# Second self attention of an eight-stage network: row maxima found by half groups, exact operands loaded earlier, and another order of products in a step

### Which function is being tuned?

```python
h = _layernorm(x, ln1_g, ln1_b)
qkv = h @ w_qkv + b_qkv
q, k, v = jnp.split(qkv, 3, axis=-1)
q = q.reshape(B, S, H, DK)
k = k.reshape(B, S, H, DK)
v = v.reshape(B, S, H, DK)
scores = jnp.einsum('bqhd,bkhd->bhqk', q, k) / np.sqrt(DK)
attn = jax.nn.softmax(scores, axis=-1)
o = jnp.einsum('bhqk,bkhd->bqhd', attn, v).reshape(B, S, D)
x = x + o @ w_o + b_o
# ... then a layer norm and a mixture of 8 experts, two for each row
```

### What was edited?

Maxima are made, turned and loaded by half groups (512 queries, 32 peaks) instead of whole groups, so there are 16 turns instead of 8, and 48 peaks instead of 80 run ahead of the loop. max_rows, part_max and max_parts shrink accordingly. For all units but the first four, both masked copies are made on ScalarE instead of one on VectorE and one on ScalarE. In DRAM the high and low parts of a head now lie side by side, so that a group's q and k come in 10 loads instead of 16 (the same bytes), and the first group is loaded as soon as the stores of the first eight units have landed, between the stores. The products that only kept TensorE running (keep_running) are gone. In a step the peaks stand one ahead of the first score, one ahead of the second, and two behind it, where they stood two and two ahead.

```diff
@@ -1640,8 +1640,10 @@
     GROUPS = B * H16 // QUAD
     STEPS = GROUPS * PER
     BANKS, SLOTS_OF_PROBS = 3, 3
-    PEAKS = BT * HALVES * QUAD
-    AHEAD = PEAKS + 16
+    PARTS = GROUPS * HALVES
+    PT = BT // HALVES
+    PEAKS = PT * HALVES * QUAD
+    AHEAD = PEAKS + PEAKS // 2
     PEAK, TURN, FOLD = "peak", "turn", "fold"
     QB = T // 512
 
@@ -1664,15 +1666,15 @@
 
 
     work_at = {t: [] for t in range(-1, STEPS + 1)}
-    for m in range(GROUPS * PEAKS):
-        g, s, x, i, tile = m // PEAKS, m % PEAKS // 8, m % 8 // 4, m % 4 // 2, m % 2
-        work_at[-1 if m < AHEAD else (m - AHEAD) // 4].append((PEAK, g, s, x, i, tile))
-    for g in range(GROUPS):
-        if g:
-            work_at[PER * (g - 1) + PER - (AHEAD - PEAKS) // 4].append((TURN, g))
+    for m in range(PARTS * PEAKS):
+        part, s, x, i, tile = m // PEAKS, m % PEAKS // 8, m % 8 // 4, m % 4 // 2, m % 2
+        work_at[-1 if m < AHEAD else (m - AHEAD) // 4].append((PEAK, part, s, x, i, tile))
+    for part in range(PARTS):
+        if part:
+            work_at[BT * part - (AHEAD - PEAKS) // 4].append((TURN, part))
         else:
             work_at[-1].insert(PEAKS + 4, (TURN, 0))
-    for part in range(GROUPS * HALVES):
+    for part in range(PARTS):
         work_at[min(BT * (part + 1) + 2, STEPS)].append((FOLD, part))
     number, count = {}, 0
     for t in range(-1, STEPS + 1):
@@ -1689,6 +1691,10 @@
         n = 1 + t % 2
         beside[UNITS + t], first = first[0:n], first[n:]
 
+    scalar_by = [0]
+    for j in range(UNITS):
+        scalar_by.append(scalar_by[-1] + (1 if j < FIRST_UNITS else 2))
+
     with Stage(nc, name) as st:
         w, bias, v_bias, loaded_w = given.w, given.bias, given.v_bias, given.loaded
         values = st.sb("values", [P, B * H16, BT, P // QUAD])
@@ -1696,12 +1702,12 @@
         k_narrow = st.sb("k_narrow", [P, 2, DC, T], BF16)
         q = st.sb("q", [P, 2, TILES, S], F32R)
         k = st.sb("k", [P, 2, TILES, S], F32R)
-        max_rows = st.sb("max_rows", [P, 2, TILES, S], F32R)
+        max_rows = st.sb("max_rows", [P, 2, 2, 512], F32R)
         ones2 = st.sb("ones2", [P, P], F32R)
         side, parity = st.sb("side", [P, 2]), st.sb("parity", [P, 2])
-        part_max = st.sb("part_max", [P, 2, QUAD, BT, HALVES])
-        minus_max = st.sb("minus_max", [P, QUAD * BT])
-        max_parts = st.sb("max_parts", [QUAD * BT, 2, P], F32R)
+        part_max = st.sb("part_max", [P, 2, QUAD, PT, HALVES])
+        minus_max = st.sb("minus_max", [P, QUAD * PT])
+        max_parts = st.sb("max_parts", [QUAD * PT, 2, P], F32R)
         probs = st.sb("probs", [P, SLOTS_OF_PROBS, 2, TILES, 512])
         flat = probs[:].rearrange("p n i r s -> p (n i r) s")
         WHOLES = 4
@@ -1727,59 +1733,62 @@
         minus_ready, max_high, max_ready = st.sem("minus_ready"), st.sem("max_high"), st.sem("max_ready")
         score_done, exp_done, value_done = st.sem("score_done"), st.sem("exp_done"), st.sem("value_done")
         sums_copied, rsum_done = st.sem("sums_copied"), st.sem("rsum_done")
-        rested = st.sem("rested")
         block = st.block()
-
-        BEFORE, EARLY = 10, 2
 
         def columns(m):
             return slice(m * 512, (m + 1) * 512)
 
         @block.sync
         def _(sp):
+            def load(g):
+                u = g % 2
+                if g >= 2:
+                    sp.wait_ge(score_done, 2 * PER * (g - 1))
+                for tile in range(TILES):
+                    of = head_of(g, 0, tile)
+                    both_q = q_dram[of:of + 2].rearrange("i l w s -> (l w) i s")
+                    both_k = k_dram[of:of + 2].rearrange("i l w s -> (l w) i s")
+                    row = SIDE * tile
+                    for dst, at, src in ((k, row, both_k), (q, row, both_q),
+                                         (k, row + 32, both_k[HD16:2 * HD16]), (k, row + 48, both_k[0:HD16]),
+                                         (q, row + 32, both_q)):
+                        sp.dma_start(dst[at:at + src.shape[0], u, :, :].bitcast(F32), src).then_inc(loaded[u], 16)
+
+            def load_max(part):
+                u = part % 2
+                sp.wait_ge(max_ready, part + 1)
+                if part >= 2:
+                    sp.wait_ge(score_done, 2 * BT * (part - 1))
+                for tile in range(TILES):
+                    for n in range(2):
+                        row = SIDE * tile + n
+                        sp.dma_start(max_rows[row:row + 1, u, :, :].rearrange("o i s -> o (i s)").bitcast(F32),
+                                     max_parts[2 * PT * tile:2 * PT * (tile + 1), n, :].bitcast(F32)
+                                     ).then_inc(max_loaded[u], 16)
+
             for j, (c, m) in enumerate(units):
                 dst = q_dram if c < DC else k_dram
                 b, x = m // (QB // B), (m % (QB // B)) * 512
                 n0 = b * H16 + (c % DC) * GH
                 for part, (src, ready, sent) in enumerate(((high, high_done, high_out), (low, low_done, low_out))):
                     sp.wait_ge(ready, j + 1)
-                    sp.dma_start(dst[part, n0:n0 + GH, :, x:x + 512].rearrange("h w s -> (h w) s"),
-                                 src[:, j % 2, :].bitcast(F32)).then_inc(sent[j % 2], 16)
+                    sp.dma_start(dst[n0:n0 + GH, part, :, x:x + 512], src[:, j % 2, :].bitcast(F32)
+                                 ).then_inc(sent[j % 2], 16)
+                if j == 2 * FIRST_UNITS - 1:
+                    for u in range(2):
+                        sp.wait_ge(high_out[u], 16 * FIRST_UNITS // 2)
+                        sp.wait_ge(low_out[u], 16 * FIRST_UNITS // 2)
+                    load(0)
+            load(1)
             for u in range(2):
                 sp.wait_ge(high_out[u], 16 * UNITS // 2)
                 sp.wait_ge(low_out[u], 16 * UNITS // 2)
-
-            def load(g):
-                u = g % 2
-                if g >= 2:
-                    sp.wait_ge(score_done, 2 * PER * (g - 1))
-                for n, (q_part, k_part) in enumerate(((0, 0), (0, 1), (1, 0), (1, 1))):
-                    for dst, src, part in ((q, q_dram, q_part), (k, k_dram, k_part)):
-                        for tile in range(TILES):
-                            row, of = SIDE * tile + n * HD16, head_of(g, 0, tile)
-                            sp.dma_start(dst[row:row + HD16, u, :, :].bitcast(F32),
-                                         src[part, of:of + 2, :, :].rearrange("i w s -> w i s")
-                                         ).then_inc(loaded[u], 16)
-
-            def load_max(g):
-                u = g % 2
-                sp.wait_ge(max_ready, g + 1)
-                for tile in range(TILES):
-                    for part in range(2):
-                        row = SIDE * tile + part
-                        sp.dma_start(max_rows[row:row + 1, u, :, :].rearrange("o i s -> o (i s)").bitcast(F32),
-                                     max_parts[2 * BT * tile:2 * BT * (tile + 1), part, :].bitcast(F32)
-                                     ).then_inc(max_loaded[u], 16)
-
-            load(0)
-            load(1)
-            load_max(0)
-            for g in range(1, GROUPS):
-                if g >= 2:
-                    load(g)
-                load_max(g)
-
-        LOADS, MAX_LOADS = 16, 4
+            for part in range(PARTS):
+                load_max(part)
+                if part and part % 2 == 0 and part // 2 + 1 < GROUPS:
+                    load(part // 2 + 1)
+
+        LOADS, MAX_LOADS = 10, 4
 
         @block.gpsimd
         def _(pool):
@@ -1817,16 +1826,16 @@
                 if used >= BANKS:
                     pe.wait_ge(shared_read, used - BANKS + 1)
                 if item[0] == PEAK:
-                    _, g, s, x, i, tile = item
-                    b, c, y = place(g)
+                    _, part, s, x, i, tile = item
+                    b, c, y = place(part // HALVES)
                     rows = slice(SIDE * tile, SIDE * (tile + 1))
-                    at = b * S + s * P
+                    at = b * S + part % HALVES * 512 + s * P
                     done = pe.matmul(bank, q_narrow[rows, y, c, at:at + P],
                                      k_narrow[rows, i, c, b * S + x * 512:b * S + (x + 1) * 512],
                                      start=True, stop=True, tile_position=(SIDE * tile, 0))
                 elif item[0] == TURN:
                     pe.wait_ge(minus_ready, item[1] + 1)
-                    done = pe.transpose(bank[0:QUAD * BT, 0:P], minus_max[:], core.ident[:])
+                    done = pe.transpose(bank[0:QUAD * PT, 0:P], minus_max[:], core.ident[:])
                 else:
                     part = item[1]
                     pe.wait_ge(sums_copied, part + 1)
@@ -1838,14 +1847,16 @@
             def score(t, i):
                 g, half, c = t // PER, t % PER // BT, t % BT
                 u = g % 2
+                part = t // BT
                 if t % PER == 0 and i == 0:
```

(77 more changed lines are left out.)

### What does the profiler show before the change?

How to read it: one execution, slowest core, us unless ns; L and a number is a source line. 1 busy time by engine, 2 the same in 40 slices (tenths; PEclk the granted TensorE clock), 3 DMA queues, 4 the chain that set the end, 5 groups by cost and what they waited for, 6 DMA issues and landing times. The chain is left out here.

```text
span 2590.6 us, 37471 instructions
## 1 busy us (share of the span) xinstructions
PE 2200.3 (85%) x12727; PEld 1308.8 (51%) x12729; DVE 1301.5 (50%) x2745; ACT 1096.7 (42%) x1963; POOL 653.2 (25%) x583
## 2 busy tenths in 40 slices
PE   5899999981967989999998599995968999777786
PEld 3333333351853433333334499993247999632554
DVE  5655555256035487888863310004561440255885
ACT  4434444430322643666675344442533444325111
POOL 1238888831421051000000132220002222120111
PEclk9999999995987988999999699997878999879898
DMA  2000000011630044233220865642046656400000
GB/s 66 5 1 10 14 13 14 22 51 62 208 119 1 1 159 58 34 53 48 34 35 6 278 200 196 197 156 88 1 164 244 199 199 197 132 13 1 1 1 33
DMA packets 142963, 214.42 MB, mean 83 GB/s; under 512 B 40928, under 2 KB 98972, under 8 KB 142828
## 3 DMA queue, kind: packets, MB, share of 16 engines
q1 hardware_dynamic: 132556, 186.10, 25.3%
q0 software_dynamic: 9696, 26.49, 2.7%
q10 hardware_dynamic: 576, 0.07, 0.0%
HBM read 182.00 MB, written 30.15 MB: 82 GB/s over the span
## 5 line engine op out<-in xcount | busy, mean ns | idle before, releaser
L2016 DVE TENSOR_REDUCE heads_part_max<-heads_shared_ps 128x1 f32<-128x512 f32 x512 | 319.2, 684 | 66.6 <-PE heads_shared_ps L1824 65.6
L2955 PE MATMUL experts_up_ps<-experts_rowT,experts_w 128*128 128x128 f32 x2864 | 343.0, 278 | 0.0
L2955 PEld LDWEIGHTS experts_up_ps<-experts_rowT,experts_w 128*128 128x128 f32 x2864 | 334.9, 195 | 0.3
L1976 ACT ACTIVATE heads_probs<-heads_score_ps 128x1024 f32<-128x1024 f32 x256 | 260.3, 1025 | 116.6 <-PE heads_score_ps L1852 104.4
L3119 DVE TENSOR_TENSOR experts_y<-experts_down_ps,experts_b_now 128x256 f32<-128x256 f32 x78 | 33.1, 425 | 491.1 <-PE experts_down_ps L2965 491.0
L1331 POOL TENSOR_TENSOR core_xT<-core_xT,heads_probs 128x1024 f32<-128x1024 f32 (+1 forms) x112 | 263.9, 2357 | 24.8 <-ACT heads_probs L1504 11.1
L3023 ACT ACTIVATE experts_hT<-experts_up_ps,experts_b_now 128x128 f32<-128x128 f32 x624 | 222.6, 368 | 48.2 <-PE experts_up_ps L2955 11.6
L1543 DVE TENSOR_REDUCE heads_part_max<-heads_shared_ps 128x1 f32<-128x512 f32 x256 | 164.5, 686 | 146.4 <-PE heads_shared_ps L1373 146.3
L2904 POOL DMA_INDIRECT y_dram<-experts_y,experts_index x101 | 102.0, 1010 | 456.3 <-DVE experts_y L3119 409.5
L1504 ACT ACTIVATE heads_probs<-heads_score_ps 128x1024 f32<-128x1024 f32 x128 | 131.1, 1024 | 177.5 <-PE heads_score_ps L1400 177.5
L2965 PE MATMUL experts_down_ps<-moe_w,experts_hT 128*128 x808 | 184.5, 379 | 0.0
(11 more groups left out here) (573 smaller groups left out, 3483.3 us busy)
## 6 DMA issues: line engine op xcount, KB each, us to landing
experts_w<-in_L_ffn_W SPq DMA_DIRECT2D x39, 1024.0 KB, 5.1
experts_w<-in_L_ffn_w SPq DMA_DIRECT2D x39, 1024.0 KB, 5.2
experts_w<-in_L_ffn_W SPq DMA_DIRECT2D x23, 512.0 KB, 4.1
experts_w<-y_dram SPq DMA_DIRECT2D x20, 512.0 KB, 6.9
experts_b_now<-in_L_ffn_b SPq DMA_DIRECT2D x78, 128.0 KB, 3.0
heads_q<-l_queries SPq DMA_DIRECT2D x64, 128.0 KB, 6.9
heads_k<-l_keys SPq DMA_DIRECT2D x64, 128.0 KB, 7.8
l1f_w<-in_L_ffn_W SPq DMA_DIRECT2D x8, 1024.0 KB, 10.9
```

The source lines that it names most:

```text
L1976: act.activation(probs[:, t % SLOTS_OF_PROBS, i, :, :], score_ps[:, i, :, :], ACT.Exp, scale=SC).then_inc(exp_done, 1)
L2016: dve.tensor_reduce(part_max[:, g % 2, 2 * tile + i, s, x:x + 1], bank, AX.X, ALU.max).then_inc(shared_read, 1)
L2955: done = pe.matmul(up_ps[:, f % 4, 0:SLOT], w1_sb[:, u, c, f * P:(f + 1) * P], rowT[:, u % 2, c, :], start=(c == 0), stop=(c == DC - 1))
```

### How long did it take before?

| | before |
|---|---|
| median of three runs | 2582.76 us (2581.14 to 2583.24) |
| the profiled execution's own time | 2592.33 us |
| its span in the profile | 2590.6 us |
| TensorE (PE) busy | 2200.3 us, 85% |
| VectorE (DVE) busy | 1301.5 us, 50% |
| ScalarE (ACT) busy | 1096.7 us, 42% |
| GpSimd (POOL) busy | 653.2 us, 25% |

### What was predicted before the run?

It took VectorE as the bound ahead of the loop and, in each step, a wait for VectorE to free a bank; 12 + 22 = 34 us off 2582.8 gave about 2549 us, range 2530 to 2573.

### Did it help?

The edit saved 0.92% of the run time.

The changed kernel takes 2560.32 us (median of four runs, 2552.61 to 2564.18), against 2583.0 us for the kernel before (four runs, 2581.14 to 2585.42). The ratio is 0.9908, with a 95% interval of 0.9883 to 0.9933: about 23 us, or 0.9%, faster. A second, later comparison gave a median of 2560.32 us again (four runs, against 2588.26 us in seven runs of the kernel before), a ratio of 0.9893 [0.9867, 0.9919].

The account below looks back on a forecast made before the run.

Parts of the forecast that it names:

- The wait for a bank: In each loop step the fourth peak's weights wait 0.38 us for VectorE; spreading peaks returns about 0.25 us of TensorE time.
- The loop's sum: In the loop: 116 x 2.85 + 12 x 2.4 = 360 us against 386, less 4 us for turns: 22 us saved.
- The 8 more turns: In the loop, 8 more turns at about 0.5 us each were to cost 4 us.
- The gap ahead of the loop: Between last value product and first score, only one item stays behind the values; alone worth some 25 us.
- The projection: Ahead of the loop, stores queue behind the first group's load: stall some 11 us, slow clock 2 us; net 12 us saved.
- The rival that would have made it slower: In the loop, splitting both peak pairs adds 0.2 us per step, projection stall eats the gain: about 2605 us; slower 0.07.
- The sum forecast: Whole kernel: 12 us ahead of the loop plus 22 us in it, 34 us off 2582.8 us.

### Why was the prediction right in direction and range, and its gain of 34 us too large?

**The main cause.** The kernel is faster because of the order of TensorE's work in the loop: the four products of maxima ("peaks") of a step stand one, one and two around its two score chains, instead of two and two ahead of them. With that one edit alone, on the old kernel, the time fell from 2583.1 to 2554.5 us and the loop from 386.9 to 358.0 us; with that edit alone taken out of the changed kernel, the time rose from 2560.3 to 2592.1 us, above the kernel before. All the other parts together cost a little: the changed kernel without the new order is 0.35% slower than before (0.17 to 0.53%), with 3.3 us gained ahead of the loop and 5.9 us lost in it.

**The wait for a bank: right.** The prediction said that the fourth product of maxima waits 0.38 us in each step because only three PSUM banks are there for it, and that spreading the products as one, one and two would give back about 0.25 us of TensorE time. The wait falls from 0.38 to 0.16 us, and a step without other work beside from 2.95 to 2.58 us. VectorE, which empties the banks, shows where the time was (timelines of the kernel before and of the changed one):

```profile
1152.69 2.48 DVE L2016 TENSOR_REDUCE heads_part_max<-heads_shared_ps 128x1 f32<-128x512 f32 x4 [0.47 <-PE heads_shared_ps L1824]
```
```profile
1159.98 7.05 DVE L2019 TENSOR_REDUCE heads_part_max<-heads_shared_ps 128x1 f32<-128x512 f32 x11
```

The first row starts behind an idle time of 0.47 us; in the second, 11 reductions follow each other with none shown. In the old order the fourth product started (at 1153.44 us) only when the first reduction had freed its bank (done at 1153.38 us); the second score and the products with the values stood behind it, and the next step's first products behind those, so VectorE sat 0.47 us in such a step without work. In the new order its pause between two steps is 0.1 us: the four reductions now fill 2.49 of 2.58 us, so little is left to gain there by order alone. A fourth bank with the old order was not tried.

The chief waits inside the loop, before and then after (engine and line, waited for, us in total, times, longest), show what to read:

```profile
PEld heads_shared_ps L1824 <- DVE heads_part_max L2016: 118.4, 201, 0.8
...
DVE heads_part_max L2016 <- PE heads_shared_ps L1824: 59.1, 110, 3.3
```
```profile
PEld heads_shared_ps L1833 <- DVE heads_part_max L2019: 112.5, 217, 0.8
...
DVE heads_part_max L2019 <- PE heads_shared_ps L1833: 19.0, 30, 1.1
```

The weight load's waits for VectorE hardly change, 118.4 to 112.5 us, since most of them pass while TensorE still streams the products with the values. What fell is the time in which VectorE sat without a product to reduce: 59.1 to 19.0 us.

**The loop's sum: right.** Forecast were 22 us off the loop; the traces show 24.2 (386.9 to 362.7). On average over the steps with maxima the step fell from 3.11 to 2.86 us, by the 0.25 us that were estimated; the 0.37 us of a step without other work beside are more. One part of the sum does not compare like with like: the 386 us are the measured loop, while the prediction's own terms give 383 (108 x 3.1 + 20 x 2.4), so by these terms alone 19 us were forecast. The 8 more turns (transposes of finished maxima) and the 8 more steps with maxima cost 4.6 us (358.0 us with whole groups, 362.7 with half groups, both in the new order) and 5.9 us in the old order.

**The gap ahead of the loop: right.** The prediction put some 25 us on the maxima that were reduced behind the values; from the last value product to the first score the time fell from 26.3 to 2.0 us.

**The projection: the step that missed.** The prediction took the first group's load among the stores as the only price there, with a stall of 11 us and 2 us of slow clock, and kept 12 us ahead of the loop. The values end 19.5 us later in the stage (61.4 to 80.8 us), and only 4.8 us are kept (87.6 to 82.8 us from the projection's start to the first score). The shape of the stores was not in the sum at all. With the old layout of q and k in DRAM put back the values ended 11.2 us sooner and the kernel took 2549.0 us; that is the term that was left out. That run puts the old loads back too, but the stores are slow without any load among them: with the new layout and the early load moved behind the stores the values still took 73.5 us. The early load itself was priced too high: it costs 7.3 us of the projection (80.8 us against these 73.5), although its stall is as long as forecast. In the trace of the changed kernel the stall is a row of VectorE, which by the code waits for a free store buffer, and one of GpSimd, which names the DMA (timeline of the changed kernel, with the queue's issues on both sides):

```profile
955.49 1.54 SPq L1775 DMA_DIRECT2D l_queries<-heads_probs  x2
968.01 2.72 SPq L1775 DMA_DIRECT2D l_queries<-heads_probs  x2
...
967.56 0.43 DVE L2005 CAST heads_probs<-heads_probs 128x512 fp32r<-128x512 f32 x1 [11.41 <-issue]
...
968.88 1.27 POOL L1804 TENSOR_TENSOR heads_probs<-heads_probs 128x512 fp32r<-128x512 f32 x1 [11.78 <-DMA l_queries<-heads_probs]
```

Two stores issued from 955.5 us on free their buffers only near 967.5 us; ten loads of 2 MB in all had been issued just ahead of them on the same queue. Yet the early load is worth having: with it behind the stores, the loop waited 12.24 us for the maxima's transfers, which had been issued behind two groups' loads, and started 5.2 us later in the stage; the kernel took 2567.2 us, 7 us more.

**Why the stores are slow.** In the old layout one store fills 128 rows of equal spacing; in the new one 8 heads of 16 rows, with the other part of each head between them. While storing, the mean share of the 16 DMA engines is 0.47 to 0.50 with the new pattern, at 145 to 164 GB/s, and 0.61 to 0.70 with the old one, at 224 to 262 GB/s; an issue on the queue takes a median of 0.57 us instead of 0.32. The DMA packets in the traces show what differs. With the new pattern 7 to 10 packets of the queue were under way at once for 88% of the time (changed kernel, 940 to 950 us) and none for 7%, so the stores were nearly always at work; with the old one 15 to 20 were for 58%, and none for 26% (old layout put back, 934 to 941 us). One packet of 2 KB took the same median of 84 to 85 ns in both. The Trainium skill, page "DMA: Bandwidth & Descriptors", section "Why a DMA increments its semaphore by 16 and not by 1", says that a copy is spread over the largest number of engines, up to 16, that divides the slowest dimension of both patterns; an estimate from that, with 8 heads as that dimension, is 8 of 16. The share of 0.50 and the 8 packets at once agree. A layout with 16 as the slowest dimension was not tried.

**The rival that would have made it slower.** It was that splitting both pairs of maxima products, which ran side by side on the two row halves, would add 0.2 us to each step. It does not: the step fell by 0.37 us. The lone product starts 0.04 us before the next product of the score's chain, lasts 0.39 us and so runs beside it. The Trainium skill, page "TensorEngine Tiling (Array Packing)", section "Key Properties", says that different tiles can execute matmuls in parallel; the trace agrees, also where the two products belong to different chains.

**Traces and medians.** The sum forecast was 34 us. In the first pair of traces the stage took 29.0 us less (474.5 to 445.5), in the second pair 28.1 (474.8 to 446.7), so the miss inside the stage is 5 to 6 us. The first medians differ by 23 us (17 to 30 by the interval), the second by 28 us (21 to 34). The rest of the program, the same work in all kernels, took between 1185.3 and 1196.9 us in eight traces. Part of that is TensorE's clock in the third pair's attention. These windows are of the kernel before and of the changed one, from that stage's start to its end (the granted clock is the third number from the end):

```profile
1782.00:1910.00 128.00, 117.44 (x592) 54.63 (x592) 70.55 (x119) 63.91 (x94) 1.11 (x2) 0.88 0.04 10
```
```profile
1751.00:1871.00 120.00, 108.40 (x592) 52.45 (x592) 70.37 (x119) 63.62 (x94) 1.10 (x2) 0.98 0.04 11
```

Both do the same 592 products. In the old kernel's trace the granted clock was 0.80 from 1810 to 1820 us, where TensorE was busy for 7.60 of the 10 us, and 0.50, 1.2 GHz, from 1820 to 1840 us, and the stage took 8 us longer; in the changed kernel's trace TensorE was busy for 7.18 of 10 us at the like place, and the clock stayed at 1.00. The changed kernel with the old layout back showed a mean of 0.87 in this stage and 129.5 us, so this does not follow the change. The first pair of traces, 39.8 us apart, flatters the change by about 10 us. Why the clock falls in some runs stays open. The masked copies on ScalarE were not taken out alone; they can cost little, as with the old layout back the values end 8.3 us later than in the kernel before, and a wait of 9.57 us behind the early load is in that.

### What carries over to other kernels?

When several chains share a few PSUM banks, look at how far apart the work that uses them stands in the in-order stream: moving two of four products behind the scores took away a wait in each step, though TensorE's busy share in the loop was 94 to 95% with either order. When a layout is changed to make loads fewer, look at what it does to the stores: DMA share and GB/s of a window with stores alone show it. A transfer put among stores on one queue delays them, but what it delays may be cheaper than what waits for it at the end.

### What did the runs show of the hardware that was not expected?

Stores of the same 256 KB, with 8 groups of 16 rows instead of 128 equal rows, kept 7 to 10 packets under way at once for most of the time instead of 15 to 20, held the 16 DMA engines at 0.47 to 0.50 and 145 to 164 GB/s instead of 0.61 to 0.70 and 224 to 262 GB/s, and took 0.57 us instead of 0.32 us to issue.

Transfers of 4 KB waited some 20 us: the maxima's four, issued from 987.5 us on behind 4 MB of loads on the same queue, released TensorE at 1008.3 us. In the kernel before, like transfers of 8 KB landed a median of 1.9 us after their issue.

The same 592 products of the third pair's attention took 119.2 to 130.4 us in eight traces: 119.2 to 119.7 us in the three with a mean granted clock of 0.98, 121.1 us in the two with 0.96, and 127.8 to 130.4 us in the three with 0.86 to 0.88.
